# x read in eight parts, and the products of matrix row 7 held in PSUM banks of their own

### What does this kernel compute?

```python
def _lap_mul(A, x):
    d = 1.0 / jnp.sqrt(jnp.sum(A, axis=-1))
    return d[:, None] * (A @ (d[:, None] * x))
z = leaky_relu(_lap_mul(A, x) @ W1 + b1, negative_slope=0.1)
sq = jnp.sum(z * z, axis=-1)
d2 = jnp.maximum(sq[:, None] + sq[None, :] - 2.0 * (z @ z.T), 0.0)
S = jnp.exp(-jnp.sqrt(d2 + 1e-10) / 2.0)
S = jnp.where(rank_in_row(S) < 4, S, 0.0)     # the 4 nearest of each row
out = layernorm(x + _lap_mul(S + A, x) @ W2 + b2)
```

### What does the change do?

x (4 MB) was read with one transfer ahead of tile 2. It is now read in eight parts of 512 KB: part 0 ahead of tile 2, and part k ahead of the tile that follows the last one of row k-1 (tiles 8, 20, 32, 42, 50, 56 and 62). Each row's scaling waits for its own part.

The products (7,0) to (7,7) now go to the second half of `score_ps`, which nothing else uses in the first reading, and stay there as one accumulation. Only (7,7), which completes the sum, is copied to `conv1_t`; (7,0) to (7,6) are neither copied nor brought back. The other products alternate between the halves of `prod_ps` by their number among the kept ones (29 of 36), and the waits count these. The first two rows of tiles above the diagonal wait for all kept products but the last.

```diff
+    KEPT = [p for p in range(LOW) if PRODUCT[p][0] < SUPERS - 1 or PRODUCT[p][1] == SUPERS - 1]
+    KEPT_NO = {PRODUCT[p]: i for i, p in enumerate(KEPT)}
...
+        def low_ps(p, start=0, size=SB):
+            if PRODUCT[p][0] == SUPERS - 1:
+                return score_ps[:, SB + start:SB + start + size]
+            at_ps = KEPT_NO[PRODUCT[p]] % 2 * SB + start
+            return prod_ps[:, at_ps:at_ps + size]
...
             for n in range(TILES1):
-                if n == 2:
-                    sp.dma_start(y1[:, :], x_in).then_inc(s_x, 16)
+                for k in range(SUPERS):
+                    if n == (LAST_OF[k - 1] + 1 if k > 0 else 2):
+                        sp.dma_start(y1[:, k * SB:(k + 1) * SB], x_in[:, k * SB:(k + 1) * SB]).then_inc(s_x, 16)
...
             def keep_product(p):
                 ii = PRODUCT[p][0]
                 act.wait_ge(s_prod_half, low_done(p, 1))
-                nc.scalar.copy(conv1_t[:, ii * SB:(ii + 1) * SB], prod_ps[:, p % 2 * SB:(p % 2 + 1) * SB]
-                               ).then_inc(s_low, 1)
+                nc.scalar.copy(conv1_t[:, ii * SB:(ii + 1) * SB], low_ps(p)).then_inc(s_low, 1)
...
-                keep_product(p)
+                if p in KEPT:
+                    keep_product(p)
...
                 dve.wait_ge(s_d, ii + 1)
+                dve.wait_ge(s_x, ii * 16 + 16)
...
-                        if k == 0:
-                            dve.wait_ge(s_x, 16)
                         finish_row(k)
...
                 if h == 0:
-                    if p > 1:
-                        pe.wait_ge(s_low, p - 1)
                     pe.wait_ge(s_y1, gg + 1)
-                    if gg > 0:
-                        pe.wait_ge(s_low, PRODUCT_NO[ii, gg - 1] + 1)
+                    if ii < SUPERS - 1 and KEPT_NO[ii, gg] > 1:
+                        pe.wait_ge(s_low, KEPT_NO[ii, gg] - 1)
+                    if 0 < gg and ii < SUPERS - 1:
+                        pe.wait_ge(s_low, KEPT_NO[ii, gg - 1] + 1)
                         for c in range(SB // BANK):
-                            at_ps = p % 2 * SB + c * BANK
-                            nc.tensor.matmul(prod_ps[:, at_ps:at_ps + BANK], ident[:, :],
+                            nc.tensor.matmul(low_ps(p, c * BANK, BANK), ident[:, :],
                                              conv1_t[:, ii * SB + c * BANK:ii * SB + (c + 1) * BANK],
                                              start=True, stop=False)
...
                 if j == 0 and k < 3:
-                    pe.wait_ge(s_low, LOW - 2 + k)
+                    pe.wait_ge(s_low, len(KEPT) - 1)
```

More of the change, by code:

```diff
@@ L697, in add_row @@
                 dve.wait_ge(s_prod_half, high_done(row_start(k + 1) - 1))
-                dve.wait_ge(s_low, PRODUCT_NO[down(k), down(k)] + 1)
+                dve.wait_ge(s_low, KEPT_NO[down(k), down(k)] + 1)
                 target = conv1_t[:, down(k) * SB:(down(k) + 1) * SB]
@@ L709, in lap @@
                 if k == 0:
-                    dve.wait_ge(s_low, LOW)
+                    dve.wait_ge(s_low, len(KEPT))
                 elif k < SUPERS - 1:
@@ L946, in _, with half_product @@
         def _(pe):
-            def half_product(m, tile, h, stationary, moving, start, stop):
+            def half_product(place, tile, h, stationary, moving, start, stop):
                 pe.wait_ge(s_tile[h], tile * 16 + 16)
@@ L951, in half_product, with late_ps @@
                     for c in range(SB // BANK):
-                        last = nc.tensor.matmul(
-                            prod_ps[:, ds((m % 2) * SB + c * BANK, BANK)], stationary(b),
-                            moving(b * SB + c * BANK), start=start and b == 0, stop=stop and b == HALF - 1)
+                        last = nc.tensor.matmul(place(c * BANK), stationary(b), moving(b * SB + c * BANK),
+                                                start=start and b == 0, stop=stop and b == HALF - 1)
                 last.then_inc(s_prod_half, 1)
+            def late_ps(m):
+                return lambda at_c: prod_ps[:, ds((m % 2) * SB + at_c, BANK)]
             def low_half(p, h):
@@ L960, in low_half @@
                 if h == 0:
-                    if p > 1:
-                        pe.wait_ge(s_low, p - 1)
                     pe.wait_ge(s_y1, gg + 1)
-                    if gg > 0:
-                        pe.wait_ge(s_low, PRODUCT_NO[ii, gg - 1] + 1)
+                    if ii < SUPERS - 1 and KEPT_NO[ii, gg] > 1:
+                        pe.wait_ge(s_low, KEPT_NO[ii, gg] - 1)
+                    if 0 < gg and ii < SUPERS - 1:
+                        pe.wait_ge(s_low, KEPT_NO[ii, gg - 1] + 1)
                         for c in range(SB // BANK):
-                            at_ps = p % 2 * SB + c * BANK
-                            nc.tensor.matmul(prod_ps[:, at_ps:at_ps + BANK], ident[:, :],
+                            nc.tensor.matmul(low_ps(p, c * BANK, BANK), ident[:, :],
                                              conv1_t[:, ii * SB + c * BANK:ii * SB + (c + 1) * BANK],
                                              start=True, stop=False)
-                half_product(p, n, h, lambda b: y1[:, (gg * PER + h * HALF + b) * F:(gg * PER + h * HALF + b + 1) * F],
-                             lambda at: tile_half(n, h, at, BANK), gg == 0 and h == 0, h == 1)
+                half_product(lambda at_c: low_ps(p, at_c, BANK), n, h,
+                             lambda b: y1[:, (gg * PER + h * HALF + b) * F:(gg * PER + h * HALF + b + 1) * F],
+                             lambda at: tile_half(n, h, at, BANK), gg == 0 and h == 0, h == 1 and (ii < SUPERS - 1 or gg == ii))
             def row_sums(ii):
@@ L1111, in late_follow @@
                     pe.wait_ge(s_added, m - 1)
-                half_product(m, m + TILE_LATE, h, lambda b: y2_now[:, h, b * F:(b + 1) * F],
+                half_product(late_ps(m), m + TILE_LATE, h, lambda b: y2_now[:, h, b * F:(b + 1) * F],
                              lambda at: late_ring[:, ds((m % 2) * (2 * HCOLS) + h * HCOLS + at, BANK)],
@@ L1148, in late_products @@
                     for h in range(2):
-                        half_product(ii, m + TILE_LATE, h,
+                        half_product(late_ps(ii), m + TILE_LATE, h,
                                      lambda b: y2_late[:, j * SB + (h * HALF + b) * F:j * SB + (h * HALF + b + 1) * F],
```

### What did one profiled run look like?

The page is one execution under the profiler, slowest core; times in us unless marked ns, Lnnn a source line. Parts: engine busy times, 40 slices in busy tenths (PEclk is TensorE's granted clock), DMA queues, the critical chain, the costliest instruction groups (busy, mean ns, idle before and its releaser), DMA issues.

```text
span 2874.8 us, 24610 instructions
## 1 busy us (share of the span) xinstructions
PE 2610.7 (91%) x9716; PEld 1616.1 (56%) x9716; DVE 2234.6 (78%) x868; ACT 1043.6 (36%) x1180; POOL 819.6 (29%) x710
## 2 busy tenths in 40 slices
PE   0479898899999996778999999999999899999998
PEld 0234343344678884556777777777777644444443
DVE  5978888887678885999999999999999922453334
ACT  0000000001566664446666667676666500000000
POOL 0000000000000000003555555565556407765500
PEclk9989999999999998999999999999999999999999
DMA  9999999997889980003343433343344489999983
GB/s 398 390 401 396 415 374 377 385 378 285 316 325 359 371 326 9 1 0 110 117 125 115 134 114 120 120 125 124 116 126 122 134 326 390 352 352 333 342 330 146
DMA packets 95489, 702.74 MB, mean 244 GB/s; under 512 B 12716, under 2 KB 26076, under 8 KB 61980
## 3 DMA queue, kind: packets, MB, share of 16 engines
q1 hardware_dynamic: 85884, 680.13, 62.7%
q0 software_dynamic: 9504, 21.22, 2.3%
HBM read 692.83 MB, written 8.47 MB: 244 GB/s over the span
## 4 chain that ended last, share of the span: by engine, by line
PE 65%; ACT 2%; DMA 1%; DVE 1%; issue 1%; SPq 0%; POOL 0%; DVEq 0%
PE score_ps L1074 26%; PE prod_ps L952 17%; PE prod_ps L1102 10%; PE prod_ps L1025 6%; PE score_ps L1067 3%; ACT scores_odd L619 1%; ACT scores_even L619 1%; PE score_ps L1140 1%; PE score_ps L1131 0%; DMA late_ring<-adj_tiles 0%; DMA y_rows<-x_y 0%; PE score_ps L1016 0%; PE score_ps L1007 0%; SPq L422 0%; DVE lower_ring L738 0%
## 5 line engine op out<-in xcount | busy, mean ns | idle before, releaser
L474 POOL TENSOR_TENSOR lower_quarters<-quarters,upper_piece 128x512 fp32r<-128x512 f32 x416 | 530.2, 1297 | 416.7 <-ACT upper_piece L593 416.7
L952 PE MATMUL prod_ps<-ring,y 128*128 128x512 f32 x928 | 423.5, 614 | 54.0 <-DMA ring<-adj_tiles 53.9
L952 PE MATMUL prod_ps<-late_ring,y_late 128*128 128x512 f32 x1024 | 444.9, 595 | 3.2 <-DMA late_ring<-adj_tiles 3.2
L1074 PE MATMUL score_ps<-z_h 128*128 128x512 f32 x1024 | 347.4, 420 | 0.0
L952 PEld LDWEIGHTS prod_ps<-ring,y 128*128 128x128 f32 x928 | 180.7, 197 | 288.8 <-issue 243.1
L619 ACT COPY scores_even<-score_ps 128x1024 f32<-128x1024 f32 x256 | 260.0, 1016 | 219.7 <-PE score_ps L1074 219.7
L660 DVE TENSOR_TENSOR half_sum<-ring 128x4096 f32<-128x4096 f32 x57 | 252.2, 4425 | 112.3 <-DMA ring<-adj_tiles 112.2
L619 ACT COPY scores_odd<-score_ps 128x1024 f32<-128x1024 f32 x256 | 260.0, 1016 | 210.5 <-PE score_ps L1074 210.5
L952 PEld LDWEIGHTS prod_ps<-late_ring,y_late 128*128 128x128 f32 x1024 | 194.5, 191 | 243.6 <-issue 241.4
L1074 PE MATMUL score_ps<-z_l,z_h 128*128 128x512 f32 x1024 | 321.8, 396 | 0.0
L1074 PE MATMUL score_ps<-z_h,z_l 128*128 128x512 f32 x1024 | 316.0, 390 | 0.0
(11 more groups left out here) (110 smaller groups left out, 2867.1 us busy)
## 6 DMA issues: line engine op xcount, KB each, us to landing
ring<-adj_tiles SPq DMA_DIRECT2D x170, 2048.0 KB, 9.7
late_ring<-adj_tiles SPq DMA_DIRECT2D x76, 2048.0 KB, 9.3
quarters<-adj_tiles SPq DMA_DIRECT2D x208, 512.0 KB, 4.0
park<-adj_tiles SPq DMA_DIRECT2D x14, 2048.0 KB, 9.7
x_y<-x_part SPq DMA_DIRECT2D x12, 512.0 KB, 3.9
y<-x_part SPq DMA_DIRECT2D x1, 4096.0 KB, 19.1
work<-d_row POOLq DMA_DIRECT2D x8, 512.0 KB, 9.1
y_rows<-x_y SPq DMA_DIRECT2D x8, 512.0 KB, 5.5
```

Source lines behind the costliest of these rows:

```text
L474: nc.gpsimd.tensor_tensor(lower_quarters[:, b, at_c], quarters[:, b, at_c], upper_pieces[i % UP][:, :].bitcast(fp32), ALU.subtract).then_i ...
L952: last = nc.tensor.matmul(prod_ps[:, ds((m % 2) * SB + c * BANK, BANK)], stationary(b), moving(b * SB + c * BANK), start=start and b == 0, ...
L1074: last = nc.tensor.matmul(score_ps[:, n % 4 * BANK:(n % 4 + 1) * BANK], still[:, t * P:(t + 1) * P], moving[:, n * BANK:(n + 1) * BANK], s ...
```

### How fast was the old version?

| | |
|---|---|
| time, median of 3 runs | 2875.17 us (2871.31 to 2876.78) |
| the profiled execution: its own time | 2876.71 us |
| its span | 2874.8 us |
| busy: TensorE matmul, VectorE | 2610.7 us (91%), 2234.6 us (78%) |
| busy: ScalarE, GpSimd | 1043.6 us (36%), 819.6 us (29%) |
| mean granted TensorE clock | 0.982 of full speed |
| moved | 702.74 MB, 244 GB/s |

### Faster or slower?

Change in run time: -0.4%.

The kernel with the change takes 2859.2 us (median of 9 runs, 2853.93 to 2866.11) against 2871.31 us before, timed beside it (9 runs, 2865.11 to 2876.78). The ratio is 0.996, 95% interval 0.995 to 0.997, so 12 us less, with some 9 to 14 us in the interval. The profiled execution took 2858.2 us, with a span of 2856.4 us.

A forecast was written before the change was run, and what follows sets the result against it. Queue and TensorE were taken to bound the first reading in turn, TensorE the rest. 7.3 + 3.4 - 4.9 = 5.9, then + 8.6 + 0.8 - 0.9, about 14.5 us off 2875.2: 2861 us, 8 in 10 between 2852 and 2867.

The forecast's parts named there:

- The first reading is bound in turn by the DMA queue and by TensorE: First reading, to 748 us: queue and TensorE bound it in turn; TensorE is full behind it, so gains should reach the end.
- Row 0 starts 7.3 us earlier: Start: two parts of x, 1.2 us each, must land before row 0's scaling instead of all of x, 9.8 us.
- Four more parts, behind the queue's stops, cost 4.9 us: Up to product (6,3): parts 2 to 5 of x enter behind the queue's stops for TensorE, 1.2 us each.
- Two reloads ahead of (6,3) give 3.4 us: Columns 1 and 2: row 7's products lose a PSUM reload each, 1.72 us apiece; TensorE's gain moves the tiles too.
- From (6,3) TensorE runs without waits: From (6,3) to the reading's end: five reloads, columns 3 to 7, save 8.6 us; ScalarE's copy wait 0.8 us.
- Part 6 gives 0.9 us back at (6,4): Late first reading: part 6 of x goes ahead of (6,4), whose tile has almost no slack, costing 0.9 us.
- The way to the other side: Queue: each part opens a bubble, 4 us instead of 1.2; about 2880 us; strongest way against the forecast, no separate chance given.
- The weaker way: Queue turns out saturated; only parts 6 and 7 and the late reloads count, 2864 us; no separate chance given.
- The share given to x in parts: First reading: 7.3 us won at the start, less 4.9 for parts 2 to 5 and 0.9 for part 6: 1.5 us.

### Why was the prediction right in its total, and how far its terms hold?

Measured: 2859.2 us, 12.1 us less than before by the medians (ratio 0.996, 0.995 to 0.997, so 9 to 14 us). Forecast: 2861 us in 2852 to 2867, 14.5 us less. That the time came out 1.8 us below the forecast, with a gain 2.4 us smaller, is luck: the forecast subtracted from 2875.2 us, and the kernel before, timed beside the change, took 2871.3.

The main cause of the outcome is that TensorE no longer brings row 7's partial sum back seven times, at 1.72 us each, 12.0 us in all; for the five times from (7,3) on the trace shows the time won in full, for the two before them that stays open. With that half of the change alone (x still read with one transfer) the kernel ran at 0.9947 (0.9928 to 0.9966) of the time before. With row 7 in its own PSUM banks, but copied out and brought back all the same, and x in parts, it ran at 0.9997 (0.9985 to 1.001). With x in parts alone it ran at 0.9992 (0.998 to 1.0005). Separate banks by themselves had little to give: before, TensorE waited once for a copy of ScalarE in the first reading, for 0.83 us.

Product (i,j) is that of tile row i and tile column j; (6,3) was the last one before that waited for its tile.

- **"The first reading is bound in turn by the DMA queue and by TensorE, and what it ends earlier passes to the end."** Right in the main. In the two first traces TensorE leaves the first reading 17.4 us earlier and issues the squares' store 16.0 us earlier. Of these 17.4 us up to 6 can be scatter: a second trace of the kernel before left the reading at 741.88 us, the first at 747.85. What lies behind the reading took 2126.0 to 2127.3 us in six of the eight traces, 2129.5 in the second of before, and 2131.4 in one where six parts of x had been moved.
- **"Row 0 starts 7.3 us earlier, since two parts of 1.2 us must land in place of all of x."** Right: the first product started at 106.76 us after 114.66 and 114.33 in the two traces of before, 7.7 us. With part 1 moved behind tile 8 it started at 105.87, and tile 8's sum followed the one before by 9.80 us in place of 11.07.
- **"Four more parts, behind the queue's stops, cost 4.9 us up to product (6,3)."** Neither confirmed nor refuted. A part sets the next tile back by 1.28 us where it was measured, ahead of tiles 2 and 8, so four would be 5.1 us. From the first product to (6,3) the two traces of before took 438.3 and 433.6 us, the two kernels with x in parts and row 7 reloaded 446.8 and 441.4: 8.2 us more. With row 7 kept it took 433.8 us with x whole and 436.8 with x in parts: 3.0 us more. Two traces of one kernel differ by 5 us here, so both fit 4.9. How much of the start's gain lives on is as open: at (6,1) the two kernels with parts and reloads stood at 354.9 and 349.1 us after 354.5 and 354.3 before, and with row 7 kept at 351.5 with parts after 357.0 with x whole.
- **"Two reloads ahead of (6,3) give 3.4 us, because TensorE's gain also moves the tiles."** Not settled. With row 7 kept and x whole, (6,3) started at 548.63 us; before it was at 552.98 and 547.89.
- **"From (6,3) TensorE runs without waits; five reloads, 8.6 us, and the 0.8 us wait for ScalarE's copy leave."** Right: with row 7 kept and x whole, this stretch took 184.4 us after 194.9 and 194.0, so 10.0 us for the forecast 9.4. With the change (7,7) starts 0.36 us after the transposition does, before with the reload and a wait of 0.83 us between them.
- **"Part 6 gives 0.9 us back at (6,4)."** Right in place and size: that tile's wait was 1.03 us, 0.97 and 1.15 in the two other kernels with part 6 there, and none with x whole or with part 6 moved to an earlier stop. The whole stretch took 186.9 us with the change, 2.5 us more than with x whole. Another 1.4 us of that are (6,3)'s first half, 10.20 us against 8.83.
- **The way to the other side, a bubble of 4 us for each part,** did not come: 1.28 us for 512 KB is 410 GB/s, where a tile of 4 MB goes at 428 (9.79 us). The Trainium skill, "DMA: Bandwidth & Descriptors", section "Rules for kernel authors", advises 1 MiB or more per transfer for maximum bandwidth. A part is half of that; at the tiles' rate it would take 1.22 us, so the loss is 0.06 us for each, behind other transfers in a full queue. (That way was summed with 13.6 us for the reloads and the wait, where the forecast's own terms make 12.8; it comes to about 2880 us with either.)
- **The weaker way, a saturated queue, so that only the last two parts and the late reloads count,** gave 2864 us, 11 us less than before. The time does not rule it out: 12.1 us lies nearer to it than to 14.5. Before, the DMA engines were busy 0.95 to 0.96 of the time from 107 to 550 us, so the queue was nearly full there. Against it speaks one trace, in which moving parts 1 to 6 ended the reading 9.3 us earlier.

So the total came out because row 7 carried nearly all of it (12.8 us forecast for it, 15 measured, 10 to 21 in the interval). The share given to x in parts, 1.5 us, is too small for these runs to confirm or to refute. No placing of the parts made the kernel measurably faster than x read whole: with row 7 kept, the ratio was 0.9947 with x whole, 0.996 with the parts as in the change, and 0.9944 (0.9925 to 0.9962) with parts 1 to 6 issued ahead of tiles for whose place the queue waits for TensorE anyway. In that last kernel the first reading ended at 721.1 us after 730.4, so the place of the parts may count, but the times do not show it. With parts 1 to 7 left out the reading ended at 717.3 us, and the kernel ran at 0.9926 (0.9909 to 0.9942), apart from the change: an earlier start does reach the end when nothing takes it back.

The Trainium skill, "PSUM — Partial Sum Buffer", section "Summary: rules for kernel authors", says to evacuate promptly because the buffer is small. Here two banks were free for the whole reading, and holding a sum in them from the column of row 0 to the last product is what gained the time. In this case the measurement speaks against prompt evacuation.

### What carries over to other kernels?

A sum that is often interrupted and resumed pays for each resumption on the matrix engine; if banks lie idle in that stage, give them to one such sum, and count the reloads times their spacing in the timeline, in stretches where that engine runs without waits. An input split to let the first consumer start earlier gains only what its later parts do not take back: here leaving the later parts out was worth 8 us against x read whole, and reading them, early or late, left no gain that the times show. Price a part by the step between two transfers behind and without it, and try the stops that the queue makes anyway. Where two resources wait for each other in turn, a start made earlier can be gone a few tiles on, so check the mark at the end of the stage, and profile the old kernel twice before a difference of some microseconds is explained.

### What did the runs show of the hardware that was not expected?

- Two traces of the same kernel agree within 0.3 us at the first product and lie 5 to 6 us apart at the end of the stage where queue and TensorE alternate; once TensorE ran without waits, the stretch repeated within 0.9 us (194.87 and 193.99).
- Behind a wait of some microseconds for a tile the next products are dearer. In the 4 us from (6,3) on with the change, after a wait of 5.99 us, the granted clock was 0.50, the lower of TensorE's two levels (1.2 in place of 2.4 GHz), and over 10 us it was 0.71; the half product took 10.20 us. At (6,4), after a wait of 1.03 us, the clock was 1.00 and a half product took 7.13. With x whole the clock over 10 us was 0.83, after a wait of 4.27 us, and the half product took 8.83. The price does not follow the length of the wait, though: over the eight traces (6,3) waited 3.5 to 7.9 us and its first half took 8.8 to 10.2, and behind the longest wait it took 9.6.

Windows with the change, from (6,3) and at (6,4) (the last three figures are PEclk, DMA share and GB/s):

```profile
543.54:547.54 4.00, 4.00 (x5) 1.85 (x6) 3.17 (x3) 0.00 (x0) 0.00 (x0) 0.50 0.97 414
...
544.00:554.00 10.00, 10.00 (x21) 4.24 (x20) 8.21 (x5) 0.00 (x0) 0.00 (x0) 0.71 1.02 433
...
609.80:616.90 7.10, 7.10 (x19) 3.28 (x19) 5.23 (x4) 0.00 (x0) 0.00 (x0) 1.00 1.00 427
```

From (6,3) with row 7 in PSUM and x read at once:

```profile
548.00:558.00 10.00, 9.37 (x24) 4.44 (x24) 9.29 (x5) 0.00 (x0) 0.00 (x0) 0.83 1.02 433
```
